# Projections by pairs of token tiles under preceding attention steps, inverse roots as powers on GpSimd, and earlier expert weight splits

**Profile.** The page is one execution under the profiler, slowest core; times in us unless marked ns, Lnnn a source line. Parts: engine busy times, 40 slices in busy tenths (PEclk is TensorE's granted clock), DMA queues, the critical chain, the costliest instruction groups (busy, mean ns, idle before and its releaser), DMA issues.

```text
span 489.4 us, 7341 instructions; the slowest of 8 cores (481.9 to 489.4 us)
## 1 busy us (share of the span) xinstructions
PE 431.3 (88%) x2574; PEld 328.1 (67%) x2574; DVE 373.2 (76%) x859; ACT 214.7 (44%) x384; POOL 204.1 (42%) x255
## 2 busy tenths in 40 slices
PE   4697989897599876979876989999999999999884
PEld 4476767575388654569655757887788877776653
DVE  5657788999776899676899977897876535568975
ACT  1554453543555332565443422423254475554340
POOL 8008665565430753540665600030000218778630
PEclk9988998999799999789998999999999999999998
DMA  5461100510000007400000001700000000000010
GB/s 151 119 142 46 64 1 1 105 37 1 1 1 1 0 1 207 116 1 1 0 2 0 0 1 41 198 1 1 2 0 1 0 1 0 3 1 0 2 53 33
DMA packets 26868, 16.39 MB, mean 33 GB/s; under 512 B 12984, under 2 KB 26064, under 8 KB 26832
## 3 DMA queue, kind: packets, MB, share of 16 engines
q1 hardware_dynamic: 26832, 15.93, 12.1%
HBM read 14.87 MB, written 1.06 MB: 33 GB/s over the span
## 4 chain that ended last, share of the span: by engine, by line
PE 46%; DVE 33%; SPq 5%; issue 5%; POOL 4%; ACT 4%; DMA 2%; DVEq 0%; POOLq 0%
PE pair_ps L638 6%; PE prT_ps L835 5%; PE proj_ps L638 5%; PE scores_ps L835 5%; PE y_ps L710 4%; PE pair_ps L692 4%; DVE den L1694 4%; DVE rs_a L1437 4%; PE pair_ps L864 3%; PE scores_ps L666 3%; PE y_ps L864 3%; DVE y_sb L1569 3%; DVE X L1597 3%; DVE rs_a L1436 3%; DVE sc L1674 2%
## 5 line engine op out<-in xcount | busy, mean ns | idle before, releaser
L1333 POOL TENSOR_TENSOR sc<-sc,mx 128x520 f32<-128x520 f32 x48 | 51.6, 1076 | 106.9 <-DVE mx L1684 106.9
L692 PE MATMUL pair_ps<-prT,vBD 128*128 128x512 f32 x96 | 55.5, 661 | 13.0 <-ACT oT L1054 7.5
L666 PEld LDWEIGHTS scores_ps<-kBD,qT 128*64 128x64 f32 x768 | 42.1, 139 | 29.2 <-issue 26.8
L710 PE MATMUL y_ps<-wo_late,oT 128*128 128x256 f32 x240 | 55.9, 385 | 0.3 <-ACT oT L1054 0.3
L666 PE MATMUL scores_ps<-kBD,qT 128*64 128x128 f32 x768 | 53.1, 283 | 0.0
L1342 POOL TENSOR_TENSOR pr<-sc,rc 128x512 f32<-128x512 f32 x48 | 51.5, 1074 | 0.0
L1067 ACT ACTIVATE sc<-sc 128x520 f32<-128x520 f32 x48 | 30.2, 635 | 47.6 <-POOL sc L1333 47.5
L710 PEld LDWEIGHTS y_ps<-wo_late,oT 128*128 128x128 f32 x240 | 45.1, 193 | 7.5 <-issue 1.2
L1694 DVE TENSOR_REDUCE den<-sc 128x8 f32<-128x520 f32 x48 | 32.9, 686 | 16.4 <-ACT sc L1067 15.8
L1328 POOL MEMSET sc<- 128x8 f32 (+1 forms) x50 | 5.6, 112 | 92.1 <-PE y_ps L864 60.5
L1323 POOL TENSOR_TENSOR bm<-bias_late,mk 128x512 f32<-128x512 f32 x32 | 43.0, 1346 | 0.0
(11 more groups left out here) (319 smaller groups left out, 1014.8 us busy)
## 6 DMA issues: line engine op xcount, KB each, us to landing
wq_landing<-in_L_cond_Wq SPq DMA_DIRECT2D x3, 1024.0 KB, 7.1
X<-in_x SPq DMA_DIRECT2D x4, 256.0 KB, 4.9
wo_early<-in_L_cond_Wo SPq DMA_DIRECT2D x1, 1024.0 KB, 8.8
wo_late<-in_L_cond_Wout SPq DMA_DIRECT2D x1, 1024.0 KB, 7.4
wo_early<-in_L_cond_w_down SPq DMA_DIRECT2D x1, 1024.0 KB, 7.3
wq_landing<-in_L_cond_w_gate SPq DMA_DIRECT2D x2, 512.0 KB, 9.6
qT<-in_L_cond_w_up SPq DMA_DIRECT2D x2, 512.0 KB, 8.2
wo_late<-in_L_cond_Wo SPq DMA_DIRECT2D x1, 1024.0 KB, 7.3
```

The costliest lines, as they stand in the source:

```text
L666: last = nc.tensor.matmul(scores_ps[b * S:(b + 1) * S, 2 * n:2 * n + 2, :].rearrange("p h j -> p (h j)"), qT[:, par, n, t * P + b * S:t * ...
L692: nc.tensor.matmul(pv_ps, vBD[:, u % 2, t, b].rearrange("p h d -> p (h d)"), prT[:, :, b * S:(b + 1) * S], start=True, stop=True).then_inc ...
L710: last = nc.tensor.matmul(y_bank(tile), oT[:, tile % 2, n, :], w["wo"][:, n, :], start=(n == 0), stop=(n == NP - 1))
L1333: nc.gpsimd.tensor_tensor(sc[:, heads, :], sc[:, heads, :], mx[:, heads].unsqueeze(2).to_broadcast([P, HALF, S + 1]), ALU.subtract).then_i ...
```

**Timings so far.**

- measured, median of 3 (lowest to highest): 494.62 us (490.25 to 499.34)
- profiled execution, span of its slowest core: 489.4 us (cores 481.9 to 489.4)
- PE busy, share of the span: 431.3 us, 88%
- DVE busy: 373.2 us, 76%
- ACT busy: 214.7 us, 44%
- POOL busy: 204.1 us, 42%
- PE idle, 0 to 50 us (granted clock 0.93): 13.7 us
- PE idle, 250 to 300 us (0.97): 7.8 us
- PE idle, 300 to 400 us (1.00), the experts: 0.4 us
- PE idle, 400 to 450 us (1.00): 0.3 us
- PE idle, 450 to 490 us (0.95): 11.2 us
- PE groups of an attention tile: scores, transposed probabilities, values, output projection: 53.1 + 28.5 + 55.5 + 85.2 us for 24 tiles
- PE groups of the projections (q and kv); query sums: 106.8 us for 24 tiles; 15.4 us for the 8 tiles of L1
- DVE groups of an L1 tile: scaled and biased scores; maxima, sums, inverses; y and x: 25.3 us for 8 tiles; 75.9 us for 24; 59.8 us for 24

**Reference program.**

```python
# x: (128, 64, 256); 16 heads of 64; one shared key and value head plus a null key
def L0(x):                       # L3 is the same with other weights
    q  = layernorm(x, g_in) @ Wq / 8
    k, v = split(layernorm(x, g_in) @ Wkv), with null_kv ahead of them
    sim = q @ k.T + bias; causal and padding masks
    return layernorm(softmax(sim) @ v @ Wo, g_out)
def L1(x):                       # as L0, but q and k are l2-normalised per head,
    ...                          # and the bias comes from a small network of positions
def L2(x):                       # 8 experts, top 2, and a shared expert
    w = top2(softmax((x @ wt.T + cond @ wg.T) / 2))
    y = sum_e w_e * (leaky(x @ w_gate[e]) * (x @ w_up[e])) @ w_down[e]
    return y + leaky(x @ sw_gate) * (x @ sw_up) @ sw_down
x = x + L0(x); x = x + L1(x); x = x + L2(x); x = x + L3(x)
```

**Change tried.**

- A projection unit is a pair of tiles (256 tokens) instead of four. The items of pair `q` are placed in the two steps of pair `q - 1`, in every layer; only pair 0 and pair 8 (the first after the experts) are projected ahead of their steps.
- A bank holds two q chunks of 256 columns, or both transposed chunks of x. The sums of squared queries become one item (`qn`) in the last place of the step ahead; the squares of all chunks are kept.
- An inverse root in the steps is one GpSimd power (`ALU.pow` with -0.5), asked for and answered by semaphores; the roots of pairs 0 and 1 and of the position network stay on VectorE.
- y is normalised and added to x by pairs, and each pair of output tiles is stored as it is done (the last two tiles singly).
- L1 has q and kv weight tiles of its own, so that its weights are split while L0 runs. The gate weights of the experts take the place of the up weights as those split during attention (steps 10 to 13), and the up weights are split at the end of attention.

```diff
-PLAIN = [[[("xT", 0), ("xT", 1)], [("kv", 0), ("q", 0)], [("kvt", 0)], [("q", 1), ("q", 2)], [], [("q", 3)]],
-         [[], [], [("q", 4)], [("q", 5), ("q", 6)], [], []],
-         [[], [], [], [("q", 7)], [], []],
-         [[], [], [], [], [], []]]
-ITEMS_PLAIN = [item for step in PLAIN for place in step for item in place]
-ITEMS_COSINE = [("xT", 0), ("xT", 1), ("kv", 0), ("q", 0), ("kvt", 0), ("q", 1), ("q", 2), ("q", 3), ("q", 4), ("kT", 0),
-                ("q", 5), ("q", 6), ("q", 7)]
-ITEMS = {"L0": ITEMS_PLAIN, "L1": ITEMS_COSINE, "L3": ITEMS_PLAIN}
-def items_of(u):
...
+PLAIN = [[[("xT", 0)], [("kv", 0), ("q", 0)], [("kvt", 0)], [("q", 1)], [], []],
+         [[], [("q", 2)], [], [("q", 3)], [], []]]
+FILLING = [PLAIN[0], PLAIN[1][:4] + [[("bias", 0)], [("bias", 1)]]]
+COSINE = [PLAIN[0], [[], [("q", 2)], [], [("kT", 0), ("q", 3)], [], [("qn", 0)]]]
...
+def prepared(s):
+    q = s // PT + 1
+    return q if q not in (MOE_PAIR, PAIRS) else None
...
+def finished(s):
+    return s // PT - 2 if s % PT == 0 and s - 4 >= first_of(s) else None
+def normalised(s):
+    q = (s + 3) // PT
+    return q if s % PT == 1 and q < PAIRS and not MOE_PAIR <= q < MOE_PAIR + PPG else None
...
+            sp.wait_ge(prep_ready, 2)
+            for k in range(KC):
+                sp.dma_start(w_gate[:, k], a["L2_cond_w_gate"][:, k * P:(k + 1) * P, :].rearrange("e p m -> p e m")
+                             ).then_inc(w_gate_landed, 16)
+            sp.wait_ge(x_done, PPL)
+            sp.dma_start(w_down, a["L2_cond_w_down"].rearrange("e m n -> m e n")).then_inc(w_down_landed, 16)
...
+                    for k in range(KC):
+                        for t in range(PT):
+                            last = nc.tensor.transpose(out_bank[:, (k * PT + t) * P:(k * PT + t + 1) * P],
+                                                       xn[:, q % 2 * PT + t, k * P:(k + 1) * P], ident[:, :])
...
+                elif kind == "qn":
+                    pe.wait_ge(const_ready, 3)
+                    pe.wait_ge(squared, NQ * (q - PPL + 1))
+                    for c in range(NP):
+                        for t in range(PT):
+                            at = t * H + 2 * c
+                            last = nc.tensor.matmul(out_bank[:, at:at + 2], sq[:, c, t * P:(t + 1) * P], pair_ones[:, :],
+                                                    start=True, stop=True)
...
+                    for i in range(2):
+                        c = 2 * n + i
+                        weights = [part[:, :, c * P:(c + 1) * P] for part in projection(layer_of(q), "q")[1]]
+                        steps = [(w[:, k, :], x[:, k, :]) for w, x in passes(weights, xnT) for k in range(KC)]
+                        for j, (lhsT, rhs) in enumerate(steps):
+                            last = nc.tensor.matmul(out_bank[:, i * PW:(i + 1) * PW], lhsT, rhs, start=(j == 0),
+                                                    stop=(j == len(steps) - 1))
                 last.then_inc(proj_done, 1)
...
-            def step(u, t):
-                tile = u * TPG + t
-                behind = t if before(u) is None else TPG
-                first = t == 0 and follows_late(u)
-                values_due = behind >= 2 and not first
+            def step(s):
+                behind = s - first_of(s)
                 def place(n):
-                    for kind, i in PLAIN[t][n] if spread(u) else []:
-                        item(u + 1, kind, i)
+                    for q, kind, i in placed(s, n):
+                        item(q, kind, i)
                 place(0)
-                if values_due:
-                    values(tile - 2, 0)
-                scores(u, t, 0)
-                if first:
-                    for n in range(NP - 2, NP):
-                        query_sums(u, n)
-                if values_due:
-                    values(tile - 2, 1)
-                scores(u, t, 1)
...
-                if t == TPG - 1 and late(u):
-                    for half in range(2):
-                        out_projection(tile - 2, half)
-                    for half in range(2):
-                        probs_transposed(tile - 1, half)
-                    for n in range(KC):
-                        item(u + 1, "xT", n)
-                    for b in range(SEQ):
-                        values(tile - 1, b)
-                    return
                 if behind >= 1:
...
+            def inverse_roots(result, values, asked, n, answered):
+                pool.wait_ge(asked, n)
+                nc.gpsimd.tensor_tensor(result, values, minus_half[:, :].to_broadcast(list(values.shape)), ALU.pow
+                                        ).then_inc(answered, 1)
+            def roots_of_x(q):
+                at = q % 2 * PT
+                inverse_roots(rstd[:, TPG + at:TPG + at + PT], var_x[:, at:at + PT], x_var, q + 1 - PT, x_root)
...
+            def roots_of_y(q):
+                at = q % 2 * PT
+                inverse_roots(rstd[:, at:at + PT], var_y[:, at:at + PT], y_var, q + 1, y_root)
+            def roots_of_keys(q):
+                inverse_roots(krn[:, :], var_k[:, :], k_var, q - PPL + 1, k_root)
+            def roots_of_queries(q):
+                inverse_roots(qr[:, :, :].rearrange("p t h -> p (t h)"), qsum[:, :, :].rearrange("p t h -> p (t h)"),
+                              proj_free[bank_of(q, "qn", 0)], nth_in_bank(q, "qn", 0) + 1, q_root)
+            def step(s):
+                more = s + 1 not in (MOE_TILES, TILES)
+                if layer(s) == "L1" and s % PT == 0:
+                    roots_of_queries(s // PT)
+                for half in range(2):
+                    shift(s, half)
+                if more:
+                    mask(s + 1)
+                normalise(s, 0)
+                if finished(s) is not None:
+                    roots_of_y(finished(s))
+                if normalised(s) is not None:
+                    roots_of_x(normalised(s))
+                if more:
+                    mask_and_bias(s + 1, 0)
+                normalise(s, 1)
+                if more:
+                    mask_and_bias(s + 1, 1)
+                if s % PT == 0 and prepared(s) is not None and layer_of(prepared(s)) == "L1":
+                    roots_of_keys(prepared(s))
+                if s == NT - 2:
+                    pool.wait_ge(proj_free[0], (nth_item(FILL_PAIR, "bias", 1) + 2) // 2)
+                    pool.wait_ge(proj_free[1], (nth_item(FILL_PAIR, "bias", 1) + 1) // 2)
+                    for half in range(SEQ):
+                        bias_causal("L1", half)
+                if NT + 3 <= s < NT + 3 + KC:
+                    split_early_low(s - NT - 3)
...
+                at = q % 2 * PT
+                if q >= PT:
+                    ve.wait_ge(xn_ready, q - 1)
+                    ts(var_x[:, at:at + PT], mv[:, TPG + at:TPG + at + PT, 1], EPS, None, ALU.add).then_inc(x_var, 1)
+                else:
+                    linked(ts(rs_in[:, :], mv[:, TPG + at:TPG + at + PT, 1], EPS, None, ALU.add))
+                    rsqrt(PT, rstd[:, TPG + at:TPG + at + PT])
+                    own.wait()
...
+            def x_shift(q):
+                at = q % 2 * PT
+                if q >= PT:
+                    ve.wait_ge(x_root, q + 1 - PT)
+                stt(shift_x[:, at:at + PT], mv[:, TPG + at:TPG + at + PT, 0], -1.0, rstd[:, TPG + at:TPG + at + PT],
+                    ALU.mult, ALU.mult).then_inc(norm_ready, 1)
...
+            def y_spread(tile, n):
+                at = tile % TPG
+                ts(var_y[:, at - n + 1:at + 1], mv[:, at - n + 1:at + 1, 1], EPS, None, ALU.add).then_inc(y_var, 1)
+            def y_centred(tile):
+                at = tile % TPG
+                own.add(stt(y_sb[:, at, :], y_of(tile), mv[:, at, 0:1], W[layer(tile)]["gout"], ALU.subtract, ALU.mult))
+            def take_in_y(tile):
+                y_stats(tile)
+                if tile % PT:
+                    y_spread(tile, PT)
+                y_centred(tile)
+            def add_y(tile):
+                at, x = tile % TPG, X[:, tile % NT, :]
+                return stt(x, y_sb[:, at, :], rstd[:, at:at + 1], x, ALU.mult, ALU.add)
+            def add_pair(q):
+                own.wait()
+                ve.wait_ge(y_root, q + 1)
+                for t in range(PT):
+                    last = add_y(q * PT + t)
+                last.then_inc(x_done, 1)
...
+            def query_norms(q):
+                bank = bank_of(q, "qn", 0)
+                ve.wait_ge(proj_done, nth_item(q, "qn", 0) + 1)
+                if q > PPL:
+                    ve.wait_ge(scores_used, 2 * PT * q)
+                    own.wait()
+                ts(qsum[:, :, :].rearrange("p t h -> p (t h)"), proj_banks[bank][:, 0:PT * H], TINY_SQ, None, ALU.max
+                   ).then_inc(proj_free[bank], 1)
...
+            def step(s):
+                q, phase = prepared(s), s % PT
+                if phase == 0 and layer(s) == "L1":
+                    query_norms(s // PT)
```

(125 more changed lines are left out.)

860 lines of the change are left out of this document (360 added, 500 removed).

**After the run.** The edit cost 6.0% of the run time.

The changed kernel takes 521.56 us (median of 4, 518.66 to 524.78) against 496.98 us for the kernel before on the same chip: a ratio of 1.060, with a 95% interval of 1.050 to 1.070. It is slower by 6%. The forecast was 469 us.

A forecast was written before the change was run, and what follows sets the result against it. TensorE was taken as the busiest engine, not kept fed. Savings of about 20 us idle, 7 clock, 4 start and 1 or 2 tail, less 2 for matmuls and 3 to 5 for exchanges, net about 26 off 494.6: 469 us, between 451 and 490.

The forecast's parts named there:

- The direction: Whole kernel: about 26 us less than 494.6 us, with chance 0.78 for faster by over 2%.
- The idle time: From 50 to 300 us: projections under every attention step remove about 20 of TensorE's 33 us idle.
- The clock: From 50 to 300 us: TensorE's granted clock rises from near 0.95 to 0.98 or more, giving back about 7 us.
- The cost of new exchanges between VectorE and GpSimd: In the steps: these exchanges, together with y chains by pairs, cost some 3 to 5 us.
- The rival named in the forecast: Slow or waiting GpSimd powers cost each of 24 steps up to 1.5 us, ending near 506 us; slower by over 2%: 0.09.
- the 0.36 us of a narrow root instruction: At the cosine layer's borders: VectorE's narrow root instructions cost 356 ns each for four values, in a long serial chain.
- The start: Ahead of the first step: projecting half as many tokens saves about 4 us.
- A 256-column matmul costs half of a 512-column one: TensorE's matmuls: half the width costs 0.12 us against 0.24, so halving is nearly free, 2 us in all.

**Why the prediction was wrong.**

**The direction.** The forecast was 26 us less; 25 us more came, 521.56 us against 496.98. The main cause is the order of the instructions. The change put the chain that makes the next pair's normalised x (statistics and shift on VectorE, the inverse root as a power on GpSimd, normalisation on ScalarE) into the second half of the odd step, behind that tile's softmax sums, and the transposes of that x at the head of the even step. TensorE runs in program order and stood there 25.2 us in 8 waits, up to 7.1 us each. Moved a step earlier and otherwise unchanged, the chain left 6.5 us of waits, and the kernel fell from 521.56 to 502.21 us. The second cause, worth 9.5 us alone, is the four wide powers on GpSimd. With both mended the kernel takes 494.24 us.

**The idle time (forecast: 20 of the 33 us that TensorE was idle between 50 and 300 us go, as projections now fill every step).** This step failed. The changed kernel is idle for 10.0, 5.7, 3.8, 8.4 and 6.8 us in the five stretches from 50 to 300, 34.7 in all. The forecast compared the sums of work per step (TensorE 14 to 16 us, VectorE 9) and concluded that TensorE would be the limit. It did not follow where in the program order of each engine the new items stand. More work per step fills gaps only if its operands are ready when its turn comes.

**The clock (forecast: TensorE's granted clock rises to 0.98 or more and gives back 7 us).** Failed with it. In L0 and L1 the granted clock was 0.88 and 0.90, against 0.94 before; the same 412 to 416 us of full-speed work took 447.6 us of busy time instead of 431.3. So about half of the loss, 16.3 of 33.6 us between the profiled executions, is not idle time but busy time at the lower clock level.

**The cost of new exchanges between VectorE and GpSimd (forecast: 3 to 5 us).** Mis-sized. A power of two values a partition took 0.72 us, but one of 32 values took 5.44 us, and four of them stood ahead of the first scaled scores of L1's pairs. With only these four back on VectorE the kernel took 512.07 us, 9.5 us less. The rival named in the forecast, a power of several microseconds in GpSimd's in-order program, was thus right for 4 of 31 powers. The forecast gave 506 us for that case, by a loss in each of 24 steps. For the narrow powers the sign was the reverse: with every root back on VectorE the kernel took 538.36 us, 17 us more than the changed kernel and 26 us more than with only the wide ones back, as 27 narrow chains of eight dependent instructions came back. The forecast also read the 0.36 us of a narrow root instruction as its cost. That is a mean with pieces of 1.0 to 1.2 us in it; undisturbed it takes 0.16 us, for two values as for four, so that halving the tile saved nothing of it.

**The start (forecast: 4 us saved by projecting half as many tokens ahead of the first step).** Failed. The first maximum of scores came at 44.6 us instead of 43.2. TensorE had the first scores at about 30 us and stood 10.0 us until 44.5, since the bias of L0 is not taken up before a group of loads has landed, at 37.4 us. In the kernel with both causes mended, that group was loaded ahead of the operands of the position network (the small network that makes L1's bias). VectorE then waited 17.2 us for those operands instead, and the ratio rose from 0.998 to 1.013.

**A term that was missing.** The sum put nothing for this: TensorE's work taken out of the start and of the expert stretch comes back in attention steps: 10 and 7 us at full clock, without either stretch getting shorter by it (the start 1.4 us longer, the experts 0.8 us shorter; TensorE's idle time in them rose from 13.4 to 26.2 us). It is part of why, with the order and the wide powers mended, the kernel is only level with the one before (494.24 us, ratio 0.998): of 221 us in L0 and L1, 14.7 us of idle time went, 8.5 us of work and 6.1 us of lower clock came.

**What held.** A 256-column matmul costs half of a 512-column one, 0.12 us against 0.24: in the changed kernel 12 of them ran in 1.42 us, 0.118 us each. TensorE's work in all is unchanged, 412 us against 416.

**What stays open.** Why the clock fell beside the sums of squared queries in L1, with TensorE busy. Spreading these sums between other matmuls did not stop it, and cost waits of up to 1.96 us for the squares; the ratio was 1.015. The short waits ahead of them are the rival, and were not tried by themselves. Nor was a semaphore of the bias's own, which could let the first step start sooner.

**What to carry to other kernels.**

Before weaving new work into a step, follow the operands of the first woven instruction back through every engine's program order; a balance of sums says who could be the limit, not who will be. A chain that crosses several engines should start a whole step before the in-order engine that needs it; this paid here only while VectorE was relieved of the narrow roots. Work that hides behind a load or another engine is free where it stands: moving it into the busy part can cost its full length. And halving a tile doubles the narrow instructions, whose cost does not fall with their width.

**What the runs showed of the hardware.**

- The time of GpSimd's power grows with its width: 0.72 us (median) for 128x2 and 5.44 us for 128x32, about 0.16 us for each further value a partition. Its multiplication of 128x512 took 1.09 us and its addition 1.31 us in the same kernel, 0.002 to 0.003 us a value. The Trainium skill's page "GPSIMD Engine Reference" (section 3.1, "Elementwise — side-by-side cycle accounting") gives about 2.6 cycles an element for a two-input instruction; at the 1.2 GHz of the same page that is an estimate of 1.1 us for 512 elements. The multiplication agrees; the power does not follow this rate.
- A small VectorE instruction can last as long as a GpSimd instruction that runs beside it. The shift of two values started at 430.68 us and took 1.14 us, until 431.82; GpSimd's bias addition ended at 431.80. The mean of the 12 shifts was 0.93 us, against 0.29 us for the 6 shifts of four values before. That the one holds the other was not tried by itself.
- The scores of tile 1, 32 records, took 3.68 us right after the 10 us wait; those of tile 0, ahead of it, took 1.97 us. The granted clock was 0.50 there and 1.00 here.
